# First cross-attention of a two-layer perceiver: values as weights, rows ahead of the plan, the gate early on ScalarE, a 64x64 fold, output by halves

### What does this kernel compute?

```python
def _L0_xattn_ref(hidden_states, memory_tokens, memory_mask, norm_w, wq, wk, wv, wo, wg):
    x = rmsnorm(hidden_states, norm_w)          # its input is a layernorm of x
    q = (x @ wq.T).reshape(B, L, NH, HD)
    k = (memory_tokens @ wk.T).reshape(B, M, NH, HD)
    v = (memory_tokens @ wv.T).reshape(B, M, NH, HD)
    attn = jnp.einsum('blhd,bmhd->bhlm', q, k) * scale
    attn = jnp.where(memory_mask[:, None, None, :], attn, -jnp.inf)
    attn = jax.nn.softmax(attn, axis=-1)
    attn = jnp.nan_to_num(attn, nan=0.0)
    out = jnp.einsum('bhlm,bmhd->blhd', attn, v).reshape(B, L, C)
    out = out @ wo.T
    gate = jax.nn.sigmoid(x @ wg.T)
    return gate * out                            # added to x
```

### What does the change do?

- The weighted sums are made the other way round: the values of one head with a block of ones (128x32) are the weights, and that head's half of the turned probabilities (64 columns) moves. Four heads' results stand on the four quarters of the partitions. Only a head's own products are made. ScalarE copies the 128x256 products to o_cols, TensorE turns them back by two transposes in the next tile, and VectorE adds them to o_run, which has half the columns.
- In the loop the next tile's keys are asked for ahead of the next tile's values.
- Before the loop the layernorm's statistics and rows are interleaved with the plan; the gate's projection and its exponential stand before the loop. After the loop ScalarE finishes the gate by a logarithm and an exponential, in place of VectorE's sum and reciprocal.
- After the loop o_norm is made without the mask in two halves (four batches each), folded by 64x64 matmuls for each head's half, copied, projected (with rows of wo in another order, loaded apart), gated and added half by half, each half with its layernorm statistics behind it.

```diff
@@ TensorE, in the loop
                     project_keys(i + 2)
+                    pe.wait_ge(pT_act, 2 * i + 1)
+                    turn_products(i)
                     project_values(i + 1)
                     pe.wait_ge(pT_act, 2 * i + 2)
-                    for g in range(G0):
-                        w = 2 * HD0 + 1
-                        mm = pe.matmul(bank[3][:, g * w:(g + 1) * w], probs0T[:, g, :], v0[:, g, :], start=True, stop=True)
+                    for m in range(DC):
+                        for h in range(2):
+                            for q in range(4):
+                                g = q * DC + m
+                                mm = pe.matmul(bank[3][q * QR:(q + 1) * QR, (2 * m + h) * S:(2 * m + h + 1) * S], v0[:, g, h, :],
+                                               probs0T[:, g, h * S:(h + 1) * S], start=True, stop=True, skip_group_check=True)
                     mm.then_inc(attended, 1)
+                def turn_products(i):
+                    pe.wait_ge(o_cols_ready, i + 1)
+                    for m in range(DC):
+                        mm = pe.transpose(bank[2][:, m * P:(m + 1) * P], o_cols[:, m * P:(m + 1) * P], ident)
+                    mm.then_inc(o_turned, 1)
@@ ScalarE, in the loop, behind the exponentials and ahead of copy_v (now two copies of 128 columns)
+                def copy_products(i):
+                    act.wait_ge(attended, i + 1)
+                    act.activation(o_cols[:], bank[3][:, 0:2 * P], ACT.Copy).then_inc(o_cols_ready, 1)
@@ VectorE, in the loop, behind shift(i + 1)
-                    v.tensor_tensor(o, o, alpha[:]..., ALU.mult).then_inc(o_scaled, 1)
-                    v.wait_ge(attended, i + 2)
-                    v.tensor_tensor(o, o, bank[3][:, 0:G0 * (2 * HD0 + 1)]..., ALU.add).then_inc(o_added, 1)
+                    add_products(i, b_last)
+                    v.tensor_tensor(o, o, alpha[:]..., ALU.mult).then_inc(o_scaled, 1)
@@ SyncE, in the loop
+                    sp.wait_ge(k0_projected, i + 2)
+                    load_ctx(n_last, ctx_k, ctx_k_loaded)
                     sp.wait_ge(v0_projected, i + 1)
                     load_ctx(n_next, ctx_v, ctx_v_loaded)
-                    sp.wait_ge(k0_projected, i + 2)
-                    load_ctx(n_last, ctx_k, ctx_k_loaded)
@@ VectorE, before the loop (begin, in place of plan_tiles and layernorm(1))
+                statistics(1, 0)
+                statistics(1, 1)
+                center(1, 0)
+                center(1, 1)
...
                 v.tensor_scalar(tile_hot[0:NT, :], ...).then_inc(tile_hot_ready, 1)
+                center(1, 2)
+                center(1, 3)
@@ TensorE, before the loop
                 mm.then_inc(q0_projected, 1)
+                for i in range(TT):
+                    for c in range(DC):
+                        mm = pe.matmul(bank[2 + i // 2][:, i % 2 * D:(i % 2 + 1) * D], xnT[:, c, tokens(i)], w0[:, 1, c, :],
+                                       start=(c == 0), stop=(c == DC - 1))
+                mm.then_inc(gate_projected, 1)
@@ TensorE, after the loop
-                for b in range(B):
-                    ...
-                    for c in range(DC):
-                        mm = pe.matmul(bank[c][:, b * S:(b + 1) * S], o_norm[:, b, c, :, :]..., const("fold"), start=True, stop=True)
-                pe.wait_ge(o0T_ready, 2)
-                for i in range(TT):
-                    ...
+                turn_products(n_tiles)
+                for h in range(2):
+                    pe.wait_ge(o_norm_ready, h + 1)
+                    for m in range(DC):
+                        for k in range(B // 2):
+                            for u in range(2):
+                                own = slice(u * S, (u + 1) * S)
+                                at = (m * B // 2 + k) * S
+                                mm = pe.matmul(bank[h][own, at:at + S], o_norm[own, h * B // 2 + k, m, :, :]...,
+                                               const("fold")[own, :], start=True, stop=True, skip_group_check=True)
+                    mm.then_inc(o_folded, 1)
+                for h in range(2):
+                    pe.wait_ge(o0T_ready, h + 1)
+                    for i in (2 * h, 2 * h + 1):
+                        ...
+                    mm.then_inc(out0_projected, 1)
@@ VectorE, after the loop
-                    flat_o = o_norm[:, own].rearrange("p b m q j -> p (b m q) j")
-                    v.tensor_tensor(flat_o, flat_o, const("own16")..., ALU.mult).then_inc(o_norm_ready, 1)
-                chain(v.tensor_scalar(gate[:], gate[:], 1.0, None, ALU.add))
-                chain(v.reciprocal(gate[:], gate[:]))
@@ ScalarE, after the loop
+                    act.activation(half_gate[i], half_gate[i], ACT.Ln, bias=1.0).then_inc(gate_log, 1)
+                    act.activation(half_gate[i], half_gate[i], ACT.Exp, scale=-1.0).then_inc(gate_ready, 1)
```

More of the change, by code:

```diff
@@ L208, in build @@
         gate_exp = sem("gate_exp")
+        gate_log = sem("gate_log")
+        gate_ready = sem("gate_ready")
         o_scaled = sem("o_scaled")
@@ L238, in build @@
         o_added = sem("o_added")
+        o_cols_ready = sem("o_cols_ready")
+        o_turned = sem("o_turned")
         attended = sem("attended")
@@ L601, in _ @@
             sp.wait_ge(w0_loaded, 32)
+            sp.wait_ge(wo_loaded, 32)
             sp.wait_ge(stored, 16)
@@ L605, in _, with turn_rows, rows_placed, begin @@
         def _(pe):
+            def turn_rows(stage, i):
+                pe.wait_ge(xn_ready, TT * LN_AT[stage] + i + 1)
+                for c in range(DC):
+                    mm = pe.transpose(turned_bank(i)[:, c, :], xn[:, i, c * P:(c + 1) * P], ident)
+                mm.then_inc(xn_turned, 1)
+            def rows_placed(stage):
+                pe.wait_ge(xnT_act, TT // 2 * (LN_AT[stage] + 1))
+                pe.wait_ge(xnT_dve, TT // 2 * (LN_AT[stage] + 1))
             def layernorm(stage, between=None):
-                s = LN_AT[stage]
                 for i in range(TT):
-                    pe.wait_ge(xn_ready, TT * s + i + 1)
-                    for c in range(DC):
-                        mm = pe.transpose(turned_bank(i)[:, c, :], xn[:, i, c * P:(c + 1) * P], ident)
-                    mm.then_inc(xn_turned, 1)
+                    turn_rows(stage, i)
                 if between:
                     between()
-                pe.wait_ge(xnT_act, TT // 2 * (s + 1))
-                pe.wait_ge(xnT_dve, TT // 2 * (s + 1))
-            def plan_tiles():
+                rows_placed(stage)
+            def begin():
                 pe.wait_ge(any_ready, 1)
-                pe.matmul(bank[0][0:NT, 0:1], const("before")[0:NT, 0:NT], tile_any[0:NT, :], start=True, stop=True)\
+                pe.matmul(bank[6][0:NT, 0:1], const("before")[0:NT, 0:NT], tile_any[0:NT, :], start=True, stop=True)\
                   .then_inc(any_turned, 1)
+                turn_rows(1, 0)
+                turn_rows(1, 1)
                 pe.wait_ge(tile_hot_ready, 1)
                 for k in range(2):
-                    pe.matmul(bank[1][0:1, k * PLAN:(k + 1) * PLAN], const("tile")[0:NT, k:k + 1], tile_hot[0:NT, :],
+                    pe.matmul(bank[7][0:1, k * PLAN:(k + 1) * PLAN], const("tile")[0:NT, k:k + 1], tile_hot[0:NT, :],
                               start=True, stop=True)
-                pe.matmul(bank[1][0:1, COUNT_AT:COUNT_AT + 1], tile_any[0:NT, :], tile_any[0:NT, :], start=True, stop=True)\
+                pe.matmul(bank[7][0:1, COUNT_AT:COUNT_AT + 1], tile_any[0:NT, :], tile_any[0:NT, :], start=True, stop=True)\
                   .then_inc(plan_turned, 1)
+                turn_rows(1, 2)
+                turn_rows(1, 3)
+                rows_placed(1)
             def l0_xattn():
@@ L698, in l0_xattn @@
                     mm.then_inc(attended, 1)
+                pe.wait_ge(pT_act, 2 * n_tiles)
+                pe.wait_ge(o_added, n_tiles + 1)
                 pe.wait_ge(k0_ready, n_tiles + 2)
-                for i in range(TT):
[L701 to L705, removed]
@@ L706, in l0_xattn @@
-                mm.then_inc(gate_projected, 1)
-                for b in range(B):
[L708 to L715, removed]
@@ L716, in l0_xattn @@
-                pe.wait_ge(gate_exp, 1)
-                pe.wait_ge(o0T_ready, 2)
[L718 to L722, removed]
+                turn_products(n_tiles)
[3 more added lines that the diff above has]
+                        for k in range(B // 2):
+                            for u in range(2):
+                                own = slice(u * S, (u + 1) * S)
+                                at = (m * B // 2 + k) * S
+                                mm = pe.matmul(bank[h][own, at:at + S], o_norm[own, h * B // 2 + k, m, :, :].rearrange("p q j -> p (q j)"),
+                                               const("fold")[own, :], start=True, stop=True, skip_group_check=True)
+                    mm.then_inc(o_folded, 1)
@@ L724, in l0_attn @@
```

(157 more changed lines are left out.)

34 lines of the change are left out of this document (20 added, 14 removed).

### What does the profiler show before the change?

How to read it: one execution, slowest core, us unless ns; L and a number is a source line. 1 busy time by engine, 2 the same in 40 slices (tenths; PEclk the granted TensorE clock), 3 DMA queues, 4 the chain that set the end, 5 groups by cost and what they waited for, 6 DMA issues and landing times.

```text
span 1008.8 us, 26794 instructions
## 1 busy us (share of the span) xinstructions
PE 933.5 (93%) x11104; PEld 640.7 (64%) x11104; DVE 422.0 (42%) x905; ACT 434.2 (43%) x767; POOL 34.4 (3%) x56
## 2 busy tenths in 40 slices
PE   4999998899999799699999999999999996779997
PEld 3899997566776655355656666666666664555654
DVE  3676767444443645232323232323232323433534
ACT  1666661222322211455566556555565563331110
POOL 0111110000000000000000000000000000200000
PEclk9999997799999899899999999999999998768999
DMA  3222222011112003223333232333333313001221
GB/s 116 59 58 59 58 53 90 1 68 58 42 45 86 0 24 123 41 50 70 71 53 76 53 77 56 75 65 75 65 75 60 59 25 95 1 1 31 89 68 37
DMA packets 57522, 58.16 MB, mean 58 GB/s; under 512 B 13148, under 2 KB 53596, under 8 KB 56284
## 3 DMA queue, kind: packets, MB, share of 16 engines
q1 hardware_dynamic: 57436, 56.87, 23.9%
HBM read 41.81 MB, written 0.52 MB: 42 GB/s over the span
## 4 chain that ended last, share of the span: by engine, by line
PE 80%; ACT 6%; DVE 5%; DMA 5%; SPq 2%; issue 2%; POOL 0%; DVEq 0%; POOLq 0%
PE banks L921 10%; PE banks L789 9%; PE banks L868 8%; PE banks L889 6%; PE banks L936 6%; PE banks L735 6%; PE banks L796 4%; PE banks L697 4%; DMA qaT<-r_heads 4%; ACT wa L1271 3%; PE banks L772 3%; PE banks L753 3%; PE banks L690 3%; PE banks L644 2%; PE banks L653 2%
## 5 line engine op out<-in xcount | busy, mean ns | idle before, releaser
L1271 ACT ACTIVATE wa<-banks 128x1024 f32<-128x1024 f32 x192 | 186.1, 1021 | 135.0 <-PE banks L921 135.0
L921 PE MATMUL banks<-q1bd,k1n 32*128 32x256 f32 (+1 forms) x1664 | 120.6, 404 | 13.0 <-ACT wa L1271 6.0
L889 PE MATMUL banks<-w,big 128*32 128x256 f32 x1664 | 109.7, 383 | 0.0
L868 PE MATMUL banks<-big,w 128*32 128x384 f32 (+1 forms) x1024 | 103.6, 524 | 0.0
L936 PE MATMUL banks<-wa,big 128*32 128x128 f32 x3072 | 101.5, 273 | 0.0
L921 PEld LDWEIGHTS banks<-q1bd,k1n 32*128 32x128 f32 (+1 forms) x1664 | 75.0, 182 | 37.9 <-ACT wa L1271 14.1
L936 PEld LDWEIGHTS banks<-wa,big 128*32 128x32 f32 x3072 | 87.5, 110 | 15.3 <-issue 1.0
L789 PE MATMUL banks<-xnT,wgu 128*128 128x512 f32 (+1 forms) x200 | 92.5, 617 | 0.0
L889 PEld LDWEIGHTS banks<-w,big 128*32 128x32 f32 x1664 | 50.2, 110 | 59.1 <-issue 38.6
L1616 DVE COPY big<-banks 128x256 f32<-128x256 f32 x100 | 42.4, 424 | 100.6 <-PE banks L889 99.8
L789 PEld LDWEIGHTS banks<-xnT,wgu 128*128 128x128 f32 (+1 forms) x200 | 37.7, 190 | 46.6 <-issue 46.0
(11 more groups left out here) (247 smaller groups left out, 1242.5 us busy)
## 6 DMA issues: line engine op xcount, KB each, us to landing
big<-in_ctxT SPq DMA_DIRECT2D x24, 384.0 KB, 4.6
qaT<-r_heads SPq DMA_DIRECT2D x96, 96.0 KB, 3.3
wa<-in_wa SPq DMA_DIRECT2D x8, 1024.0 KB, 4.9
wgu<-in_gu SPq DMA_DIRECT2D x17, 256.0 KB, 2.6
big<-in_ctxT SPq DMA_DIRECT2D x8, 512.0 KB, 4.6
qaT<-r_heads SPq DMA_DIRECT2D x32, 128.0 KB, 4.0
ctx_k<-in_ctxT SPq DMA_DIRECT2D x27, 128.0 KB, 2.1
ctx_v<-in_ctxT SPq DMA_DIRECT2D x26, 128.0 KB, 2.1
```

Source lines behind the costliest of these rows:

```text
L868: mm = pe.matmul(key_bank(n, m)[own, 0:w], w1[:, 1, c, m * P + q * QR:m * P + (q + 1) * QR], ctxc[j][:, :, c, :], start=(c == 0), stop=(c ...
L889: mm = pe.matmul(value_bank(b, t)[own], ctxc[j][:, t - CHUNK[j], c, own], w1[:, 2, c, :], start=(c == 0), stop=(c == DC - 1), skip_group_c ...
L921: mm = pe.matmul(bank[4 + q][0:keys, m * 256:(m + 1) * 256], k1n[j % 2][own, m, o:o + keys], q1bd[u][own, m, :, :].rearrange("p h q -> p ( ...
L1271: act.activation(p1_half(t, m)[0:keys, :], pair[2 + m][0:keys, :], ACT.Exp, scale=HD1 ** -0.5).then_inc(p1_ready, 1)
```

### How fast was the old version?

| what | value |
|---|---|
| measured, three runs | 1004.5, 1004.38, 1012.45 us (median 1004.5) |
| profiled execution: its time, its span | 1010.7 us, 1008.8 us |
| TensorE, VectorE, ScalarE busy in the whole span | 93%, 42%, 43% |
| from one tile's bias product to the next tile's | 79.09 to 84.25 us: 5.16 us |
| 60 to 90 us, within the loop: TensorE, VectorE, ScalarE busy | 30.00, 20.90, 18.87 us |
| layernorm's first statistics, first query projection (chain of waits) | 10.20 us, 14.94 us |
| last sum of products in the loop, first matmul of the fold | 156.63 us, 163.50 us |
| granted clock 150-160, 160-170, 170-180, 180-190, 190-200 us | 1.00, 0.65, 0.67, 0.66, 1.00 |
| first wait for a tile's bias row (23.90 us) | 2.89 us |

### What was predicted before the run?

The prediction took TensorE to bound the loop over the first cross-attention's 25 live tiles. Its sum was 1004.5 - 12 (loop) - 7 (end) + 1 (start) = 986.5; it predicted 986 us, 977 to 993 in 8 of 10 cases.

### Did it help?

The edit saved 2.6% of the run time.

The changed kernel takes 980.65 us (median of four runs, 978.53 to 983.29), the kernel before 1005.12 us beside it: a ratio of 0.9742, 95% interval 0.969 to 0.9794. That is 24.5 us less; 986 us with a range of 977 to 993 us had been predicted. The profiled execution of the kernel before (1010.7 us) lies 5.6 us over its median, so the two traces stand 32.1 us apart.

What follows compares the result with a forecast made beforehand.

Steps and rivals of the forecast that it cites:

- The loop: 25 live tiles of the first cross-attention: TensorE is the limit; less work in its queue saves about 0.5 us a tile, some 12 us.
- The price of the new sums: Weighted sums in the loop: 32 records at 0.7 to 1.05 us a tile, from later records of 33 ns; before, 1.87 us.
- The two transposes that turn the products back: In each loop tile: two added TensorE transposes cost 0.26 us, priced by eight that take 1.09 us.
- The other waits: In the loop: ScalarE gains 0.5 us and stays below the tile; the bias row's round trip, some 4.1 us, also fits.
- The end: After the loop to the output projection's end: half the columns, no mask pass and work by halves save about 7 us.
- TensorE's clock: At the end of the stage: TensorE is at half rate there, and no gain from its clock was counted on.
- The start: Before the first tile: layernorm about 3.5 us earlier, against the gate's records now standing there; taken as 1 us lost.
- The gate's projection: Before the first tile: its 16 records, hidden at the end before, cost 4 to 6 us, like the output's 16.
- The way to a slower time: In the loop: 32 small records each pay a full 110 ns weight load, 3.5 us a tile, about 1050 us; slower 0.03.

### Why was the prediction right, and where its steps were off?

The time lay 5 us under the forecast and inside its range. The main cause of the gain is the one named: the weighted sums' new form on TensorE, the engine that bounds the loop. With the old form alone put back the kernel took 997.55 us and not 980.65. The shorter end of the stage comes behind it. That the sum came so near is in part luck: in the loop two errors nearly cancelled, and some 4 to 7 of the 24.5 us, by the traces, arise in stages that no edit touches.

- **The loop: forecast 0.5 us a tile, some 12 us; measured 0.41 us a tile, 9.9 us.** That TensorE bounds the loop was right: with the old weighted sums alone put back into the changed kernel the tile went from 4.75 to 5.15 us and 25 tiles from 118.4 to 128.2 us. The price of the new sums was too high: 0.7 to 1.05 us had been put down, 0.58 us on the chain were measured where 1.71 stood before. With 64 moving columns a record took 18 ns, where the one with 128 that it was priced by took 33. The two transposes that turn the products back cost 0.22 us where 0.26 had been put. TensorE's queue thus lost 1.71 - 0.58 - 0.22 = 0.91 us a tile, nearly twice the forecast, and 0.49 us of it came back.
- **The step that failed in the loop: nothing was put down for what TensorE loses behind the short records.** It stands 0.27 us ahead of the next tile's bias rows, and those and the scores take 0.22 us more on the chain than before (0.89 and not 0.67 us). The other waits did fit into the tile, as had been said. The bias row landed 0.7 us before TensorE took it, and taking 0.45 us of idle time out of VectorE's chain left the loop as it was (118.1 us for 25 tiles). With the values' projection moved between the short records and the loop's end TensorE's loss went, but 25 tiles still took 118.5 us: the move also delays SyncE's request for the values and, behind it, the one for the bias row, for which TensorE then waited (11.5 us over 18 tiles by its weight loads). What the tile would be with only the loss gone is open.
- **The end: forecast 7 us, measured 9.2 us, of which some 2.5 us are not the change's for certain.** The chain from the last bias rows to the fold fell from 12.2 to 8.3 us. With every step waiting for both halves again the end grew by 3.9 us. No gain had been counted on TensorE's clock, yet the output projection's 16 records took 6.06 us before, with the granted clock at 0.50 for most of it, and 3.71 us with the output as a whole, at 1.00. But with 224 unused bytes and no other edit the kernel before ran fold and projection in 2.01 and 5.17 us and not 3.69 and 6.06, and its end took 28.5 us and not 31.0. Against that trace the end is 6.7 us shorter.
- **The start: forecast 1 us lost, measured 1.5 us won between the two traces.** The query projection came 3.75 us earlier (11.19 and not 14.94 us). The gate's projection, moved in front of the loop, was put at 4 to 6 us and took 3.45 us on the chain. The first bias rows come at 21.5 to 22.8 us in seven traces of the changed kernel and its variants, and at 22.5 to 23.2 us in three of the kernel before with and without unused bytes: no loss, and a gain of about 1 us that is hardly clear of the spread.
- **Not in the sum: the places of the buffers.** The values' tile and o_run changed size, and every later buffer moved. The copies that spread a later stage's norms landed in 3.0 us and not 3.3, and that stage, untouched, ran 2.8 us shorter. 32 unused bytes in the changed kernel took this back, and its median was 4.6 us higher (985.21 us; the kernel before took 1005.17 us beside it and 1005.12 beside the changed one). 224 unused bytes in the kernel before gave that stage 3.3 us, but its whole time did not move clearly (ratio 0.9993, 0.9962 to 1.0025).
- **Not in the sum: the clock in an untouched stretch.** Between the second layer's weighted sums and the last layernorm's statistics the two traces differ by 6.9 us (61.5 and 54.6), with a mean granted clock of 0.68 and 0.81. This is no single odd trace: three of the kernel before with and without unused bytes have 61.4 to 63.7 us there, seven of the changed kernel and its variants 54.5 to 57.0. What sets the clock there was not tried, and executions without a trace do not show it.
- **The way to a slower time did not come about.** The 32 records do not pay 110 ns for each weight load: 32 of them take 0.58 us in all, 18 ns each.

So between the traces of the changed kernel and of the kernel before the first stage brings 20.6 us (1.5 start, 9.9 loop, 9.2 end). Between the changed kernel's and that of the kernel before with 224 unused bytes, whose later buffers stand as in the changed kernel to the multiple of 256, it brings 17.4 of 24.5 us (1.0, 9.7 and 6.7), and of the 7.1 us in untouched stages 6.8 lie in the stretch with the other clock. The first stage is thus worth some 17 to 21 us, where 18 had been forecast; how the rest divides between the buffers' places and the clock stays open.

### What carries over to other kernels?

When work leaves the engine that bounds a loop, price anew what stays on that engine, the idle time and the slower records behind the new ones included: here 0.91 us left the queue and 0.41 arrived, and the rest was lost on TensorE itself. Short records that run four at a time are worth it even with more of them. When an experiment moves one instruction, write out what is asked for behind it: moving the values' projection also moved the request for the bias row, and the run could not show what it was made for. And before crediting an edit, look at the rows of untouched stages, in more than one trace: a changed buffer size moved one of them here, the clock another, and an unused pad is a cheap test of the first.

### What did the runs show of the hardware?

Copies of the same bytes from one buffer to another on the chip landed in a median of 3.0 us when the source began on a multiple of 256 bytes and of 3.2 to 3.3 us when it began 32 or 64 bytes past one. The Trainium skill, "DMA: Bandwidth & Descriptors", section "How a descriptor splits into AXI transactions", says that a descriptor that does not start on a 256-byte boundary fetches extra beats from the boundary below it; by that rule the aligned copies are the faster ones, and here they are. The same rule makes 64 bytes past no cheaper than 32, and here 3.2 us stand beside 3.3. An unused pad moves source and destination together, so the runs do not separate the two.

Weight loads of 32 columns for four column groups overlap almost wholly: in the changed kernel's first 125 us 667 of them last 109 ns each and keep the loading side busy for 10.3 us, 15 ns each.

```profile
L736 PEld LDWEIGHTS banks<-probs0T,v 128*32 128x32 f32 x667 | 10.3, 109 | 7.0 <-issue 7.0
```

The 0.27 us ahead of the bias rows follow records in 32-column form and are gone when records in full form stand between. The Trainium skill, "TensorEngine Tiling (Array Packing)", section "Key Properties", says that a change of tiling mode drains TensorE. The trace has a wait at such a place. But with the values' projection moved behind the short records the form changes there too, and TensorE does not stand: the short records run 0.65 us from 81.32 us and the projection starts at 81.90. So a change of form alone did not cost 0.27 us, and the runs do not tell whether the wait is an instruction stream that falls behind 18 ns records or the end of the loop.

The granted clock in one untouched stretch differed between kernels that execute the same 412 records there; VectorE and ScalarE have the same busy time, TensorE 42.3 and 35.0 us. The kernel before had a mean granted clock of 0.68 there, and 0.60 and 0.68 with 32 and 224 unused bytes; the changed kernel and its variants had 0.76 to 0.81. Rows of the windows from the last weighted sum of the second cross-attention to the last layernorm's statistics (us; TensorE, weight loads, VectorE, ScalarE, GpSimd busy; clock; DMA), the kernel before and then the changed one:

```profile
844.20:905.70 61.50, 42.32 (x412) 31.83 (x402) 25.74 (x62) 18.77 (x48) 7.84 (x16) 0.68 0.00 1
```

```profile
819.30:873.90 54.60, 34.96 (x412) 26.40 (x403) 25.68 (x61) 18.78 (x48) 7.85 (x16) 0.81 0.00 1
```
